# Histogram one-hots compared from bf16 tiles in SBUF, laid out lane by lane with the 50 columns innermost

## The edit

The digits lie in SBUF as int32. Now two small subtractions first make, for each of the 50 columns, the digit less the start of each run (4 runs of 32 for lo, 7 runs of 14 for hi), as bf16; the comparison then reads `counting` (0 to 31, repeated 50 times) and these differences, all bf16 in SBUF, and writes the one-hots with the 50 columns innermost. The matmuls read one column of each with a step of 50 elements.

```diff
-            iota_ps, weight = banks[:, 1, 0:P], banks[:, 3, BANK - 32:BANK - 32 + G]
+            weight = banks[:, 3, BANK - 32:BANK - 32 + G]
...
-            lo = sb(c2, "lo", [P, 2 * G, P], BF16)
-            hi = sb(c2, "hi", [P, 2 * G, NB], BF16)
+            lo = sb(c2, "lo", [P, P, 2 * G], BF16)
+            hi = sb(c2, "hi", [P, NB, 2 * G], BF16)
+            LO_RUN, HI_RUN = 32, 14
+            LO_PARTS, HI_PARTS = P // LO_RUN, NB // HI_RUN
+            counting = sb(c2, "counting", [P, LO_RUN, 2 * G], BF16)
+            off_lo = sb(c2, "off_lo", [P, LO_PARTS], I32)
+            off_hi = sb(c2, "off_hi", [P, HI_PARTS], I32)
+            rest_lo = sb(c2, "rest_lo", [P, LO_PARTS, 2 * G], BF16)
+            rest_hi = sb(c2, "rest_hi", [P, HI_PARTS, 2 * G], BF16)
...
+                        for k, rest, off, parts in ((0, rest_lo, off_lo, LO_PARTS), (1, rest_hi, off_hi, HI_PARTS)):
+                            last = nc.vector.tensor_tensor(
+                                rest[:, :, :], digit[:, k, :, :].rearrange("p g e -> p (g e)").unsqueeze(1).to_broadcast([P, parts, 2 * G]),
+                                off[:, :].unsqueeze(2).to_broadcast([P, parts, 2 * G]), ALU.subtract)
+                        link.then(last)
                         if later(c):
                             dve.wait_ge(onehot_used, c)
-                        for k, (hot, width) in enumerate(((lo, P), (hi, NB))):
+                        for hot, rest, run_of, parts in ((lo, rest_lo, LO_RUN, LO_PARTS), (hi, rest_hi, HI_RUN, HI_PARTS)):
                             last = nc.vector.tensor_tensor(
-                                hot[:, :, :], iota_ps[:, 0:width].unsqueeze(1).to_broadcast([P, 2 * G, width]),
-                                digit[:, k, :, :].rearrange("p g e -> p (g e)").unsqueeze(2).to_broadcast([P, 2 * G, width]),
+                                hot.rearrange("p (a b) e -> p a b e", b=run_of),
+                                counting[:, 0:run_of, :].unsqueeze(1).to_broadcast([P, parts, run_of, 2 * G]),
+                                rest[:, :, :].unsqueeze(2).to_broadcast([P, parts, run_of, 2 * G]),
                                 ALU.is_equal)
                         last.then_inc(onehot_ready, 1)
...
-                                last = nc.tensor.matmul(hist[:, e * NB:(e + 1) * NB], lo[:, 2 * g + e, :], hi[:, 2 * g + e, :],
+                                last = nc.tensor.matmul(hist[:, e * NB:(e + 1) * NB], lo[:, :, 2 * g + e], hi[:, :, 2 * g + e],
                                                         start=False, stop=False)
```

More of the change, by code:

```diff
@@ L1129, in _ @@
                     link_far, link_near, plan = Steps(dve, vstep), Steps(dve, vstep_near), Steps(dve, pstep)
-                    SETUP, FAR_STEPS, NEAR_STEPS = 5, 15, 14
+                    SETUP, FAR_STEPS, NEAR_STEPS = 7, 16, 15
                     nc.vector.memset(found[:, 1, 0:D], 0.0)
                     nc.vector.memset(zero[:, :], 0.0).then_inc(init_done, 1)
-                    nc.vector.tensor_copy(iota_ps, iota_row[:, 0:P])
+                    nc.vector.tensor_copy(counting[:, :, :], iota_row[:, 0:LO_RUN].unsqueeze(2).to_broadcast([P, LO_RUN, 2 * G]))
+                    nc.vector.tensor_scalar(off_lo[:, :], iota_row[:, 0:LO_PARTS], float(LO_RUN), None, ALU.mult)
+                    link_far.then(nc.vector.tensor_scalar(off_hi[:, :], iota_row[:, 0:HI_PARTS], float(HI_RUN), None, ALU.mult))
                     link_far.then(nc.vector.tensor_scalar(lane[:, :], iota_col[:, 0:1], 1.0, None, ALU.add))
```

## What the kernel has to compute

```python
h_proj = jnp.einsum('nd,rde->rne', h, relation_weight)            # 32 relations
att = jnp.sum(h_proj[etype, src] * jnp.tanh(h_proj[etype, dst] + efeat), axis=-1)
att_exp = jnp.exp(att - segment_max(att, dst)[dst])
h_nb = segment_sum(h[src] * (att_exp / segment_sum(att_exp, dst)[dst])[:, None], dst)
out = leaky_relu((h + h_nb) @ res_w1.T) + leaky_relu(h * h_nb @ res_w2.T)
x = layernorm(x + out)
# the second layer needs how often each node occurs in src and in dst
out_deg = clip(segment_sum(ones, src), 1.0)
in_deg  = clip(segment_sum(ones, dst), 1.0)
x = layernorm(x + segment_sum((x / out_deg[:, None])[src], dst) / in_deg[:, None])
```

## The kernel as it stood

| | |
|---|---|
| time, median of 3 runs | 10922.55 us (10918.24 to 10925.68) |
| the profiled execution | 10925.23 us, its span 10923.4 us |
| POOL busy | 7970.3 us (73%) |
| DVE busy | 5370.6 us (49%) |
| PE busy | 3470.1 us (32%) |
| ACT busy | 2352.8 us (22%) |
| 400 to 4000 us (far chunks) | POOL 2753.00, PE 2622.16, DVE 2084.89 us busy |
| 4170 to 6500 us (near chunks) | DVE 2131.09, POOL 1721.42, PE 322.44 us busy |
| 6700 to 10800 us (between the layers, second layer) | POOL 3045.79, ACT 1081.98, DVE 641.75 us busy |

### Profiler output for the unedited kernel

How to read it: one execution, slowest core, us unless ns; L and a number is a source line. 1 busy time by engine, 2 the same in 40 slices (tenths; PEclk the granted TensorE clock), 3 DMA queues, 4 the chain that set the end, 5 groups by cost and what they waited for, 6 DMA issues and landing times. The chain is left out here.

```text
span 10923.4 us, 83842 instructions
## 1 busy us (share of the span) xinstructions
PE 3470.1 (32%) x19430; PEld 3078.6 (28%) x19596; DVE 5370.6 (49%) x5501; ACT 2352.8 (22%) x2118; POOL 7970.3 (73%) x8066
## 2 busy tenths in 40 slices
PE   5477777777777774111111113000000000000001
PEld 2266666666666664111111113000000000000001
DVE  4455555555555557999999997211111111111113
ACT  3211111111111111111111113222222222222221
POOL 2477777777777777777777776677777777777776
PEclk8755555555555555555555555555555555555555
DMA  9866666666666665444444443122222222222122
GB/s 357 291 173 172 172 173 171 171 173 174 173 172 174 171 171 144 119 117 119 115 118 119 119 118 72 45 53 53 53 50 53 53 53 50 53 53 53 50 53 51
DMA packets 1326817, 1318.59 MB, mean 121 GB/s; under 512 B 1051705, under 2 KB 1097433, under 8 KB 1313707
## 3 DMA queue, kind: packets, MB, share of 16 engines
q1 hardware_dynamic: 1037881, 748.08, 24.6%
q0 software_dynamic: 251552, 361.81, 14.8%
q10 hardware_dynamic: 37344, 208.28, 4.9%
HBM read 774.28 MB, written 543.26 MB: 121 GB/s over the span
## 5 line engine op out<-in xcount | busy, mean ns | idle before, releaser
L1109 POOL DMA_INDIRECT gs<-table,idx_s x3125 | 3290.8, 1053 | 1091.0 <-issue 961.9
L1455 POOL DMA_INDIRECT gy<-ytab,idx x3125 | 2948.2, 943 | 1011.7 <-issue 952.1
L1399 PEld LDWEIGHTS banks<-win,pick 128*125 128x125 f32 x9900 | 2129.6, 331 | 293.9 <-issue 279.4
L1399 PE MATMUL banks<-win,pick 128*125 (+1 forms) x9900 | 2135.6, 415 | 90.6 <-DVE pick L1167 87.9
L1490 DVE TENSOR_TENSOR_SCAN run<-keep,add 128x1664 f32<-128x1664 f32 (+1 forms) x126 | 453.2, 3597 | 3013.7 <-ACT add L1520 3013.7
L1113 POOL DMA_INDIRECT gd<-table,idx_d x1375 | 1410.1, 1025 | 419.0 <-issue 419.0
L540 PE MATMUL ps_cm<-tail,mask_m 128*128 128x64 f32 x196 | 43.7, 423 | 4004.2 <-DVE mask_m L475 4004.2
L1382 PE MATMUL banks<-hi,lo 128*128 128x98 bf16 x6250 | 511.5, 276 | 2119.2 <-DVE hi L1153 2119.2
L540 PEld LDWEIGHTS ps_cm<-tail,mask_m 128*128 128x128 f32 x196 | 42.3, 332 | 4005.5 <-DVE mask_m L475 4005.5
L1382 PEld LDWEIGHTS banks<-hi,lo 128*128 128x128 bf16 x6250 | 500.0, 141 | 2132.6 <-DVE hi L1153 2132.6
L1153 DVE TENSOR_TENSOR lo<-banks,digit 128x6400 bf16<-128x6400 f32 x125 | 853.1, 6824 | 390.9 <-PE banks L1382 388.5
(11 more groups left out here) (238 smaller groups left out, 4339.9 us busy)
## 6 DMA issues: line engine op xcount, KB each, us to landing
proj_d<-found SPq DMA_DIRECT2D x330, 512.0 KB
win<-table SPq DMA_DIRECT2D x660, 240.0 KB
table<-rows SPq DMA_DIRECT2D x98, 1536.0 KB, 10.7
sums<-rowbuf ACTq DMA_DIRECT2D x124, 825.0 KB, 5.4
ef<-in_edge_attr_dram SPq DMA_DIRECT2D x125, 800.0 KB
sums<-rowbuf ACTq DMA_DIRECT2D x124, 800.0 KB, 3.4
keyb<-step_keys SPq DMA_DIRECT2D x330, 234.4 KB
gd<-proj_d SPq DMA_DIRECT2D x70, 800.0 KB, 5.9
```

Of the source, the lines that this page charges most:

```text
L1109: pool.indirect_dma_start(out=gs[:, s, g, :], out_offset=None, in_=table_vec, in_offset=bass.IndirectOffsetOnAxis(ap=idx_s[:, s, g:g + 1], ...
L1399: nc.tensor.matmul(acc[k][0:MT, bass.ds(slots[t] * D, D)], pick[:, k, t * MT:(t + 1) * MT], win[:, k, bass.ds(at_w, 1), :].rearrange("p o ...
L1455: pool.indirect_dma_start(out=gy[:, s, g, :], out_offset=None, in_=ytab, in_offset=bass.IndirectOffsetOnAxis(ap=idx[:, s, g:g + 1], axis=0 ...
```

## Measured

The kernel now needs 3.4% more time.

The changed kernel takes 11297.69 us (median of 8 runs, 11287.36 to 11301.75) against 10922.27 us for the kernel before in the same comparison (8 runs): ratio 1.0343, 95% interval 1.0332 to 1.0354. It is 375 us slower, although VectorE has 624 us less to do.

What follows compares the result with a forecast made beforehand. The prediction took GpSimd's gathers to bound far chunks, and near ones once VectorE is quicker. Held gathers add 175 us near and 230 far: 10922 + 405, about 11325 us, range 11150 to 11530.

Steps and rivals of the forecast that it cites:

- GpSimd bounds the far chunks and is close behind VectorE in the near ones: Far, GpSimd's gathers bound at 67.7 us a chunk; near, VectorE nearly fills 35.1 us, GpSimd needs 33.4.
- The comparisons take half the time: On VectorE, packed 16-bit operands cut lo from 6.82 to about 3.5 us and hi from 5.25 to about 2.7.
- The hold: Comparisons reading two SBUF tiles delay GpSimd's gathers: 2.9 us by lo, 1.5 by hi, about 4.2 a chunk with subtractions.
- The term for far: In the 55 far chunks, held gathers add 4.2 us a chunk, 230 us in all.
- the sum: Whole kernel: 10922 us before plus 405 us, about 11325 us.
- far VectorE's slack takes the longer histogram: Far, strided reads slow the histogram's matmuls, but VectorE's slack of 6.5 + 5 + 4 us should take it.
- The way to the other side: Packed bf16 comparisons hold up nothing: far stays, near falls to 33.4 us, 120 us less, 10803 us; faster given 0.09.

## Afterwards

### Why the prediction was right

It forecast 11,325 us (11,150 to 11,530), slower; 11,298 us was measured. The main cause of the outcome: both inputs of the new comparisons lie in SBUF, and each comparison holds up the gather that GpSimd starts meanwhile, 4.3 to 4.4 us a chunk for the two (lo and hi), on the engine that bounds nearly all chunks. With nothing but the counting tile put into PSUM (and lo cut into shorter runs so that it fits there), the kernel took 10909.6 us, 0.9978 of before, where the change as it stands took 1.0343 of it; with nothing but the iota of the kernel before put into SBUF, and no other part of the change, it took 12032.3 us.

- GpSimd bounds the far chunks and is close behind VectorE in the near ones: right. It had waited 1.7 us a near chunk for indices and far for nothing but issue; when VectorE became quicker, the near chunk went by the gathers (VectorE's wait for rows 490.9 us in 2000 us). The 35.1 us for a near chunk, got from a count of 57 comparisons in 2000 us, is 34.9 us by the count of gathers (1431/25).
- The comparisons take half the time: right, 3.49 and 2.70 us (3.5 and 2.7 forecast); the two subtractions, forecast at about 1 us, 0.37 and 0.52 us.
- The hold, forecast at 2.9 us by lo and 1.5 by hi: right, 2.97 and 1.37 us near, 2.57 and 1.78 far. The Trainium skill, page "SBUF — State Buffer", section "Who interferes with whom", states that a VectorE instruction with two SBUF inputs contends with a GpSimd instruction that reads SBUF, and one with at most one does not outside the two-port modes. The trace agrees with that rule: a gather that starts during lo or hi takes 3.65 and 2.31 us with both inputs in SBUF, 0.94 to 0.95 with one in PSUM.
- The term for far, 4.2 us a chunk or 230 us, was a little too large: 199 us, 3.6 a chunk. The comparisons did hold gathers for 4.35 us, but 0.21 us were put down to hi before too, and the picks held them for 2.28 us instead of 2.76 (3.9 gathers a chunk met a pick, for 4.6). Near 182 us were measured for 175. The stretch behind the last gather of the edge stage became 16 us shorter, which the sum did not have; the cause is not shown.
- That far VectorE's slack takes the longer histogram (its wait of 6.5 us for gathered rows, the 5 us that it saves, the 4 us by which the gathers are later): true for this kernel, which had 10.4 us of waiting for rows left. But the wait of 6.5 us alone was no slack for that delay. With the layout alone, which lengthens the histogram by 5.4 us and leaves the comparisons long, nothing should have been lost by that count, and the kernel took 11197.3 us; with the pick of walk 1 made ahead of the comparisons it took 10984.8 us. The delay ran through the pick to TensorE, which then waited 3.5 us a chunk for it, and from there through the later picks to the indices, for which GpSimd waited 5.0 us a chunk.
- The way to the other side, no hold and 10,803 us, was priced too low: without the hold 10909.6 us were measured. It took near chunks at 33.4 us (34.0 measured) and far chunks unchanged (68.6 for 67.7). The holds by picks, additions and subtractions that stay came out 0.3 us a near chunk and 0.85 us a far chunk worse than before; that they shift with the schedule was left out of that price.

The gain that the change was able to bring was small from the start. VectorE's saving of 5 us a chunk was worth at most the 1.7 us that GpSimd waited near, 120 us; 61 us of it appear when the hold is taken away, and the far chunks give 51 of them back.

### What to carry to other kernels

Before an operand is moved, look at what the engine that bounds the stage does during the operation: an operand in PSUM may be what keeps GpSimd's gathers from being held, and an operation that holds them costs about its own length less the part of a gather's period that has passed, each time, even when it has become shorter itself. Both can be had at once: with one bf16 operand in PSUM the comparison kept its double rate and held up nothing, though all that was won against the kernel before was 0.2%. A wait of an engine in a ring of engines is slack only for delays that end in that wait; a delay that leaves the ring at another place (here a pick behind a long comparison) finds the slack of the engine it reaches.

### What the runs showed of the hardware

- Of the gathers that met lo in the changed kernel, all that started 0.08 us or more into it were held, and those that started at most 0.03 us into it were not. A held gather ends 0.81 to 0.83 us after a VectorE operation with two SBUF inputs, however long that is (1.8, 3.5, 6.8 us), and 1.22 to 1.24 us after it where a pick follows at once. The next gather is held by the next such operation anew, and packed bf16 at the double rate changes nothing in that but the length. With one input in PSUM or a single SBUF input, the addition into `add` and the two reductions held none of 295 and 220 gathers between 1000 and 6450 us of the kernel before.
- The pick, an operation with one tile as input (uint8 to f32), holds gathers too: in the kernel before, from 1000 to 6450 us, all 113 gathers that started during one (more than 0.1 us before its end) were held, in the median to 1.52 us.
- A packed bf16 comparison takes 3492 ns for 6,400 elements with one input in PSUM and 3493 to 3496 ns with both in SBUF; with f32 in PSUM and int32 it took 6824. The Trainium skill, page "VectorE: DVE Perf Modes", section "The perf-mode tier table (the rule you actually need)", puts `tensor_tensor` with any operand in PSUM at the single rate, while its section "Why PSUM operands drop a tier" allows the packed double rate. The measurement decides for the second: 6400 elements in 3.49 us.
- 50 pairs of weight load and matmul with both operands read at a step of 50 bf16 elements (100 bytes) took 9.41 to 9.45 us, 188 ns each. Packed, at the same granted clock of 0.50 (1.2 GHz), they took 4.26 to 4.29 us, 85 ns each; the 4.02 us of a single chunk in the kernel before had a mean granted clock of 0.55. The Trainium skill, page "Advanced Engine Details and Errata", section "Memory Cachelines", says that accesses which go to another 16-byte line each time pay a penalty; the trace agrees in that the reads at a step are slower. Which of the two operands sets the 188 ns was not tried.
- The granted clock of TensorE differs with the layout. In the kernel before it rose to 2.4 GHz 90 times between 440 and 6700 us, for 3.4 us each time, during the packed histogram's matmuls or within 0.7 us behind them; in the four kernels with the strided histogram it stayed at 0.50 from 440 us on. That this costs time here is not shown: with the counting tile in PSUM it stayed at 0.50 too, and the kernel took 10909.6 us.
